# A transformer layer with two experts per token: batch 0's expert results stored in sorted order and gathered, sorted rows read back in two halves

## The chip, the cores and the metric

One Trainium2 chip, one of its cores. The metric is the device time of one execution in microseconds (us). Engines are called by their names or by the profile's letters: TensorE (PE for its matmuls, PEld for its weight loads), VectorE (DVE), ScalarE (ACT), GpSimd (POOL), SyncE (SP), which here issues DMAs and computes the addresses of weight loads. Everything is float32 unless said otherwise.

## The reference

```python
D, H, E, K, DFF = (128, 16, 8, 2, 512)       # x is (2, 512, 128), the context (2, 154, 128)
q = _ln(latents, ...)
x = latents + _mha(q, q, ...)                # self attention, 16 heads of 8
x = x + _mha(_ln(x, ...), _ln(tokens, ...))  # cross attention
h = _ln(x, ln_g, ln_b)                       # the part around the change:
logits = h @ rw.T + rb
vals, idx = jax.lax.top_k(logits, K)         # two experts of eight for each token
gates = jax.nn.softmax(vals, axis=-1)
h1 = gelu(h @ fc1_w[e].T + fc1_b[e])         # for the chosen experts e
eo = h1 @ fc2_w[e].T + fc2_b[e]
out = x + sum over the two picks of gate * eo
```

## The kernel before

Each of the two batches has 512 tokens, in four tiles of 128. An order of steps written out by hand (`ORDER_OF_STEPS`) is walked by every engine: each engine does its own part of each step, in that order, and semaphores tie them together. A step is named kind:number, such as `e1:14`. Attention takes the first 180 us or so. The end of it, for batch 1, overlaps the routing of batch 0.

Routing works by sorting. A token has two picks (expert and gate), so a batch has 1024 rows. Step `place:b` counts on TensorE how many rows come before each, and VectorE turns this into `at`, the place of each pick in the order sorted by expert. Step `scat:b` on GpSimd sends the normalised tokens to `sorted_rows[b]` in memory, by eight indirect DMAs of 128 rows each (four tiles, two picks). Each row carries two more numbers: the place that it comes from (the token's result row) and its expert, so it has 130 numbers. Step `loadx:b` on SyncE reads the 1024 sorted rows back into SBUF as eight tiles of 128 rows (`xs`, which lies in the tile `hidden`), and `xT:2b` and `xT:2b+1` turn four tiles each: four transposes on TensorE into the one bank `ps_x`, then a copy with scale and bias on ScalarE into `xT`.

The experts work in cells. A cell is one sorted tile with one expert; a tile in which experts meet has a cell for each, so 8 + 7 = 15 cells are enough for a batch, and there are 30 (cells 0 to 14 for batch 0, 15 to 29 for batch 1). For cell n, `stage:n` is SyncE's load of the expert's first weights (256 KB, three buffers: it waits until cell n-3 has used its own), `e1:n` is 4 matmuls for hidden activations of 128 x 512 with GELU on ScalarE, `e2:n` is 4 matmuls back to 128 x 128. VectorE copies the result into one of eight slots of `e_out` (which lies in `k_part`, the name in the profile), and `est:n` on GpSimd scatters those 128 rows into `expert_rows[b]` in memory, by a list `to` that VectorE works out in `xT:2b` with eleven small instructions from the numbers that came with the rows; a row that does not belong to the cell's expert goes to a spare place. So after the last scatter the results lie token by token, and `egat:b` reads them back by two plain DMAs into `y_sb` (in `q_part`), VectorE multiplies by the gates and adds to `x_out` in four groups of two instructions, and `store:b` writes the output.

PSUM has three slots (`SLOTS = 3`) that attention's scores, `e1` and `e2` take in turn: use n waits until use n-3 has been read.

Of the kernel before, what the change touches and what calls it, by code (L numbers as in the profile page):

```python
# [5 lines left out]
F32 = mybir.dt.float32  # L6
# [52 lines left out]
ROW = D + 2  # L59
HIDDEN = 3  # L60
# [35 lines left out]
    e1:15 stage:16 est:10 stage:17 est:11-12 e1:16 est:13 stage:18 est:14 e1:17 e2:15-16 stage:19-20 e1:18 e2:17  # L96
# [101 lines left out]
def build(nc, x, ctx_in, w_in, w_rep, w_out, cols, rows, fc1_w, fc2_w, fc2_b, out, sorted_rows, expert_rows):  # L198
    ctx = ExitStack()
    with ctx:  # L200
# [3 lines left out]
        def sem(name):  # L204
# [66 lines left out]
        xs = hidden[:, HIDDEN:].rearrange("p c s -> p (c s)")[:, 0:B * TILES * ROW] \  # L271
            .rearrange("p (b t c) -> p b t c", b=B, t=TILES)
# [18 lines left out]
        at_sum = sb("at_sum", [P, PICKS, QT])  # L291
        at = sb("at", [P, B, PICKS, QT], U32)
        pick_gate = sb("pick_gate", [P, B, PICKS, QT])
# [6 lines left out]
        to = sb("to", [P, B, CELLS], U32)  # L300
# [35 lines left out]
        xs_loaded = [sem(f"xs_loaded{b}") for b in range(B)]  # L336
        e_ready = sem("e_ready")
        staged = [sem(f"staged{k}") for k in range(STAGES)]
        e_sent = [sem(f"e_sent{k}") for k in range(OUT_BUFS)]
        y_loaded = [[sem(f"y_loaded{b}{h}") for h in range(2)] for b in range(B)]  # L340
# [19 lines left out]
        def max_row(row, b, g):  # L360

            pitch = B * G * S
            return bass.AP(tensor=q_tile, offset=row * pitch + (b * G + g) * S,
                           ap=[[32 * pitch, 4], [1, S]]).bitcast(F32)

# [17 lines left out]
        def _(sp):  # L383
# [10 lines left out]
            for step in PLAN:  # L394
# [35 lines left out]
                elif kind == "loadx":  # L430
                    sp.wait_ge(scattered[n], 16 * PICKS * QT)
                    sp.dma_start(xs[:, n], sorted_rows[n].rearrange("(t p) c -> p t c", p=P)).then_inc(xs_loaded[n], 16)
# [13 lines left out]
                elif kind == "egat":  # L446
                    for k in range(OUT_BUFS):
                        sp.wait_ge(e_sent[k], 16 * len(range(k, CELLS * (n + 1), OUT_BUFS)))
                    if n == 0:
                        sp.wait_ge(q_moved[3], 16 * G * len(Q_PARTS))  # L450
                    else:
                        sp.wait_ge(combined, 2)
# [11 lines left out]
        def _(pool):  # L464
# [63 lines left out]
            for step in PLAN:  # L528
# [37 lines left out]
                elif kind == "scat":  # L566
                    pool.wait_ge(placed, n + 1)
                    for t in range(QT):
                        for k in range(PICKS):
                            nc.gpsimd.indirect_dma_start(  # L570
                                sorted_rows[n], bass.IndirectOffsetOnAxis(ap=at[:, n, k, t:t + 1], axis=0),
                                x_rows[:, n, t], None).then_inc(scattered[n], 16)
                elif kind == "est":
                    b, i = n // CELLS, n % CELLS
                    if i == 0:
                        pool.wait_ge(sent_to, b + 1)
                    pool.wait_ge(e_ready, n + 1)
                    nc.gpsimd.indirect_dma_start(  # L578
                        expert_rows[b], bass.IndirectOffsetOnAxis(ap=to[:, b, i:i + 1], axis=0),
# [119 lines left out]
        def _(dve):  # L699
# [11 lines left out]
            for step in PLAN:  # L711
# [137 lines left out]
                elif kind == "place":  # L849
# [12 lines left out]
                    nc.vector.tensor_reduce(at_sum[:, :, :], at_part[:, :, :, :], AX.X, ALU.add)  # L862
# [402 lines left out]
```

## Time and profile before

| | us |
|---|---|
| median of 3 runs | 287.14 |
| lowest and highest | 283.61, 289.28 |
| the profiled execution, its own time | 284.0 |
| its span from the first to the last instruction | 282.0 |
| TensorE busy with matmuls | 240.5 |
| VectorE, ScalarE busy | 170.4, 156.9 |
| GpSimd busy | 88.6 |

The profiled execution lies near the lowest of the timed runs; 2.0 us of its time lie outside its span. Busy times are sums over the whole span. They tell little about this change, which touches the last 100 us; there one must look at which wait ends last in each stretch.

### The profile page before, as it was taken

The numbers are of one execution on the slowest core, as the hardware profiler recorded it, in microseconds if no ns is written. First come the engines' busy times: TensorE is split into PE (matmuls) and PEld (weight loads), VectorE is DVE, ScalarE is ACT, GpSimd is POOL, SyncE is SP. The second block draws the span as 40 slices with busy tenths as digits, with TensorE's granted clock in tenths as the row PEclk, the third lists the DMA queues.
The fourth block names the chain that finished last, engine by engine and source line by source line (L and its number), as shares of the span: only waits on it lengthen the run. The fifth ranks groups of instructions, "written<-read, shape, count | busy, mean of one in ns | idle before, by whom it ended". The sixth has DMA issues, their size and how long they took to land.

```text
span 282.0 us, 5199 instructions
## 1 busy us (share of the span) xinstructions
PE 240.5 (85%) x1486; PEld 135.1 (48%) x1486; DVE 170.4 (60%) x369; ACT 156.9 (56%) x279; POOL 88.6 (31%) x147
## 2 busy tenths in 40 slices
PE   7878797999999989999879869996499994998960
PEld 2434223234334522333423436243398994998950
DVE  3899979799998975657832597631706513114123
ACT  1444345569788867885576213682278563655620
POOL 2531009114002280002120020066104777353540
PEclk9999557799999968999989975799589998899995
DMA  7103031010110022300123100011534556367513
GB/s 240 31 23 89 23 92 42 0 42 5 44 28 0 5 77 56 83 16 5 43 78 77 37 2 2 7 38 49 177 114 140 161 170 207 121 206 242 164 40 112
DMA packets 17899, 21.76 MB, mean 77 GB/s; under 512 B 2869, under 2 KB 10481, under 8 KB 17873
## 3 DMA queue, kind: packets, MB, share of 16 engines
q1 hardware_dynamic: 16113, 17.96, 21.9%
q0 software_dynamic: 1472, 3.03, 3.1%
q10 hardware_dynamic: 288, 0.43, 0.5%
q8 instruction: 14, 0.23, 0.3%
q14 instruction: 12, 0.10, 0.1%
HBM read 13.98 MB, written 3.56 MB: 62 GB/s over the span
## 4 chain that ended last, share of the span: by engine, by line
PE 29%; DMA 9%; DVE 8%; POOL 6%; issue 5%; ACT 1%; SPq 0%; DVEq 0%; ACTq 0%; POOLq 0%
PE ps_r L1176 6%; PE ps_r L1193 5%; POOL sorted_rows L570 5%; PE ps_r L1084 3%; DMA hidden<-sorted_rows 3%; DVE row_max L798 3%; PE ps_x L956 3%; DMA sorted_rows<-x_rows,at 2%; PE ps_r L1055 2%; PE ps_o L1104 2%; PE ps_o L1116 2%; DMA expert_rows<-k_part,to 2%; PE ps_o L1111 2%; DMA fc_stage<-fc_w 1%; DMA q_part<-expert_rows 1%
## 5 line engine op out<-in xcount | busy, mean ns | idle before, releaser
L656 ACT ACTIVATE probs<-ps_r 128x1024 f32<-128x1024 f32 (+1 forms) x88 | 84.2, 986 | 35.0 <-PE ps_r L1084 28.8
L794 DVE TENSOR_REDUCE row_max<-ps_r 128x2 f32<-128x1024 f32 x64 | 75.3, 1220 | 10.6 <-PE ps_r L1044 9.7
L691 ACT ACTIVATE hidden<-ps_r,cols_sb 128x128 f32<-128x128 f32 x120 | 33.6, 378 | 20.1 <-PE ps_r L1176 20.1
L562 POOL CAST max_part<-row_max 128x16 fp32r<-128x16 f32 x16 | 3.2, 200 | 119.3 <-issue 79.0
L578 POOL DMA_INDIRECT expert_rows<-k_part,to x30 | 29.0, 967 | 32.3 <-DVEq L922 28.3
L1104 PE MATMUL ps_o<-probs,v_aug 128*9 128x512 f32 x256 | 37.4, 660 | 0.0
L1084 PE MATMUL ps_r<-q_tile,k_tile 32*128 32x512 f32 x128 | 32.7, 538 | 3.6 <-DVE row_max L794 2.1
L1044 PE MATMUL ps_r<-k_tile,q_tile 32*128 32x512 f32 x128 | 33.5, 536 | 2.4 <-DVE k_tile L758 1.0
L1176 PE MATMUL ps_r<-xT,fc_stage 128*128 (+1 forms) x240 | 33.2, 290 | 1.8 <-issue 0.9
L920 DVE COPY k_part<-ps_r 128x128 f32<-128x128 f32 x30 | 8.7, 291 | 39.6 <-PE ps_r L1193 39.6
L1176 PEld LDWEIGHTS ps_r<-xT,fc_stage 128*128 128x128 f32 x240 | 30.9, 205 | 2.5 <-issue 2.3
L1193 PE MATMUL ps_r<-fc_sb,hidden 128*128 x240 | 31.4, 278 | 0.8 <-ACT hidden L691 0.7
L1193 PEld LDWEIGHTS ps_r<-fc_sb,hidden 128*128 128x128 f32 x240 | 29.2, 194 | 1.3 <-issue 1.2
L798 DVE TENSOR_REDUCE row_max<-ps_r 128x4 f32<-128x616 f32 x32 | 24.0, 795 | 5.9 <-PE ps_r L1055 5.4
L1084 PEld LDWEIGHTS ps_r<-q_tile,k_tile 32*128 32x128 f32 x128 | 13.3, 200 | 24.8 <-issue 21.3
L1044 PEld LDWEIGHTS ps_r<-k_tile,q_tile 32*128 32x128 f32 x128 | 14.3, 210 | 21.9 <-issue 12.1
L570 POOL DMA_INDIRECT sorted_rows<-x_rows,at x16 | 15.6, 975 | 11.9 <-DVE x_rows L867 7.7
L663 ACT ACTIVATE o_raw<-ps_o 128x512 f32<-128x512 f32 x16 | 9.6, 601 | 8.6 <-PE ps_o L1111 3.3
L804 DVE RECIPROCAL o_rden<-ps_x 128x16 f32<-128x16 f32 x16 | 4.1, 255 | 16.2 <-PE ps_x L956 16.0
L1055 PE MATMUL ps_r<-kc_pairs,q_tile 64*128 64x308 f32 x64 | 12.2, 422 | 0.7 <-DVE row_max L798 0.6
L956 PE MATMUL ps_x<-ident,o_raw 128*128 128x128 f32 x64 | 10.2, 281 | 1.9 <-ACT o_raw L663 0.8
L1116 PE MATMUL ps_o<-probs,vc_diag 128*128 128x512 f32 x16 | 10.3, 734 | 0.7 <-ACT probs L656 0.7
(172 smaller groups left out, 269.6 us busy)
## 6 DMA issues: line engine op xcount, KB each, us to landing
fc_stage<-fc_w SPq DMA_DIRECT2D x30, 256.0 KB, 3.3
q_tile<-q_part SPq DMA_DIRECT2D x36, 64.0 KB, 2.1
fc_sb<-fc_w SPq DMA_DIRECT2D x8, 256.0 KB, 3.0
hidden<-sorted_rows SPq DMA_DIRECT2D x2, 520.0 KB, 4.0
q_part<-expert_rows SPq DMA_DIRECT2D x4, 256.0 KB, 3.1
k_tile<-k_part SPq DMA_DIRECT2D x12, 64.0 KB, 2.1
x_sb<-x SPq DMA_DIRECT2D x2, 256.0 KB, 4.5
fc_sb<-w_rep SPq DMA_DIRECT2D x1, 512.0 KB, 5.2
```

Of the source, the lines that this page charges most:

```text
L570: nc.gpsimd.indirect_dma_start(sorted_rows[n], bass.IndirectOffsetOnAxis(ap=at[:, n, k, t:t + 1], axis=0), x_rows[:, n, t], None).then_inc ...
L578: nc.gpsimd.indirect_dma_start(expert_rows[b], bass.IndirectOffsetOnAxis(ap=to[:, b, i:i + 1], axis=0), e_out[:, n % OUT_BUFS], None).then ...
L656: nc.scalar.activation(probs[:, i:i + w], ps_r[:, slot("s", r), 0:w], ACT.Exp, scale=SCALE).then_inc(s_read, 1)
L691: ins = nc.scalar.activation(hidden[:, n % HIDDEN, c * P:c * P + P], ps_r[:, slot("s", r), c // 2, c % 2 * P:c % 2 * P + P], ACT.Gelu, bia ...
L794: nc.vector.tensor_reduce(heads[:, 2 * pair:2 * pair + 2, t], ps_r[:, slot("m", r)], AX.X, ALU.max).then_inc(m_read, 1)
L798: nc.vector.tensor_reduce(heads[:, :, t].rearrange("p (a i) -> p a i", a=2), ps_r[:, slot("m", r), :, 0:2 * T].rearrange("p a (i k) -> p a ...
L956: mm = nc.tensor.transpose(ps_x[0:cols_of, t * P:t * P + P], src(t), ident[:, :])
L1044: mm = nc.tensor.matmul(ps_r[:, to, a], q_tile[rows_j, b, g, t * P:t * P + P], k_tile[rows_j, b, g, :], start=True, stop=True, tile_positi ...
L1084: mm = nc.tensor.matmul(ps_r[:, to, a], keys, q_tile[rows_j, b, g, :], start=True, stop=True, tile_position=(32 * j, 0))
L1104: mm = nc.tensor.matmul(ps_o[32 * j:32 * j + DH + 1, :], v_aug[:, b, c, 4 * g + j], probs[:, region(n) + j], start=first, stop=last, tile_ ...
L1176: mm = nc.tensor.matmul(ps_r[:, to_slot, c // 2, c % 2 * P:c % 2 * P + P], fc1_stage[:, n % STAGES, c * P:c * P + P], place_of, start=True ...
L1193: mm = nc.tensor.matmul(ps_r[:, to_slot, 0, 0:D], hidden[:, n % HIDDEN, c * P:c * P + P], fc2_at[:, bass.ds(weights_from[n] + c * P, P)], ...
```

## The change

Four things are different.

1. The results of batch 0's cells are stored as they are, by fifteen plain DMAs of 64 KB on SyncE (`est:0` to `est:14`), cell after cell in sorted order, each when its copy is ready. `expert_rows[0]` needs no spare place any more.
2. For batch 0, `egat:0` has no reads on SyncE. A new step `pick:0-7` on GpSimd, behind `est:14` and ahead of `e1:17` in the order, waits for all fifteen stores and fetches the rows of each token tile and pick by eight indirect DMAs from memory into `y_sb`. Their list `cell_at` comes from `place:0`: the place of the row plus 128 times its expert.
3. Batch 0's rows carry no extra numbers, so its rows have 128 numbers (`WIDTH`), `placed` is signalled earlier, and the eleven instructions of `xT:0` on VectorE go. Those of batch 1 move from `xT:2` to `xT:3`.
4. The sorted rows of both batches are read back in two halves of four tiles with a semaphore each. `xT` waits for its half, and `e1` at cells 0 and 4 of a batch for the first and the second half's copies, where the first cell waited for both.

```diff
@@ order of steps
-    e1:15 stage:16 est:10 stage:17 est:11-12 e1:16 est:13 stage:18 est:14 e1:17 e2:15-16 stage:19-20 e1:18 e2:17
+    e1:15 stage:16 est:10 stage:17 est:11-12 e1:16 est:13 stage:18 est:14 pick:0-7 e1:17 e2:15-16 stage:19-20 e1:18 e2:17
@@ SyncE
                 elif kind == "loadx":
                     sp.wait_ge(scattered[n], 16 * PICKS * QT)
-                    sp.dma_start(xs[:, n], sorted_rows[n].rearrange("(t p) c -> p t c", p=P)).then_inc(xs_loaded[n], 16)
+                    for h in range(2):
+                        sp.dma_start(xs[n][:, 4 * h:4 * h + 4],
+                                     sorted_rows[n].rearrange("(t p) c -> p t c", p=P)[:, 4 * h:4 * h + 4]) \
+                            .then_inc(xs_loaded[n][h], 16)
...
-                elif kind == "egat":
+                elif kind == "est" and n < CELLS:
+                    sp.wait_ge(e_ready, n + 1)
+                    sp.dma_start(expert_rows[0][n * P:n * P + P], e_out[:, n % OUT_BUFS]) \
+                        .then_inc(cell_stored[n % OUT_BUFS], 16)
+                elif kind == "egat" and n == 1:
@@ GpSimd
                             nc.gpsimd.indirect_dma_start(
                                 sorted_rows[n], bass.IndirectOffsetOnAxis(ap=at[:, n, k, t:t + 1], axis=0),
-                                x_rows[:, n, t], None).then_inc(scattered[n], 16)
+                                x_rows[:, n, t, 0:WIDTH[n]], None).then_inc(scattered[n], 16)
-                elif kind == "est":
+                elif kind == "pick":
+                    t, k = n // PICKS, n % PICKS
+                    if n == 0:
+                        for buf in range(OUT_BUFS):
+                            pool.wait_ge(cell_stored[buf], 16 * len(range(buf, CELLS, OUT_BUFS)))
+                        pool.wait_ge(q_moved[3], 16 * G * len(Q_PARTS))
+                    nc.gpsimd.indirect_dma_start(
+                        y_sb[:, n], None, expert_rows[0],
+                        bass.IndirectOffsetOnAxis(ap=cell_at[:, k, t:t + 1], axis=0)).then_inc(y_loaded[0][n // 4], 16)
+                elif kind == "est" and n >= CELLS:
@@ VectorE
                 elif kind == "xT":
-                    b, half = n // 2, n % 2
-                    if half == 0:
-                        dve.wait_ge(xs_loaded[b], 16)
+                    b = n // 2
+                    if n == 3:
+                        for h in range(2):
+                            dve.wait_ge(xs_loaded[b][h], 16)
...
                     for h in range(2):
-                        dve.wait_ge(y_loaded[n][h], 16)
+                        dve.wait_ge(y_loaded[n][h], 64 if n == 0 else 16)
@@ TensorE
-                    if i == 0:
-                        pe.wait_ge(misc_read, max(MISC_USE["xT", 2 * b], MISC_USE["xT", 2 * b + 1]) + 1)
+                    if i % 4 == 0 and i < TILES:
+                        pe.wait_ge(misc_read, MISC_USE["xT", 2 * b + i // 4] + 1)
```

On GpSimd, from batch 0's first results on, the kernel before has five scatters of results, batch 1's eight scatters of tokens, and 25 scatters of results:

```order
L578 DMA expert_rows<-k_part,to 2944x128 [waits e_ready,sent_to,rstd_ready]
L578 DMA expert_rows<-k_part,to 2944x128 [waits e_ready] x4
L570 DMA sorted_rows<-x_rows,at 1024x130 [waits placed]
L570 DMA sorted_rows<-x_rows,at 1024x130 x7
L578 DMA expert_rows<-k_part,to 2944x128 [waits e_ready] x10
L578 DMA expert_rows<-k_part,to 2944x128 [waits e_ready,sent_to]
L578 DMA expert_rows<-k_part,to 2944x128 [waits e_ready] x14
```

and the changed kernel has, in the same place:

```order
L583 DMA sorted_rows<-x_rows,at 1024x130 [waits placed,rstd_ready]
L583 DMA sorted_rows<-x_rows,at 1024x130 x7
L592 DMA q_part<-expert_rows,cell_at 128x128 [waits cell_stored5,cell_stored4,cell_stored6,cell_stored3,cell_stored7,cell_stored2,q_moved3,cell_stored1,cell_stored0]
L592 DMA q_part<-expert_rows,cell_at 128x128 x7
L600 DMA expert_rows<-k_part,to 2944x128 [waits e_ready,sent_to]
L600 DMA expert_rows<-k_part,to 2944x128 [waits e_ready] x14
```

The fifteen scatters of batch 0 are gone, and between the tokens of batch 1 and its results stand eight gathers, of which the first waits for every store.

On SyncE, from the weight load of cell 21 on (`stage:21`; the row with `s_filled` is its wait), the kernel before has the two reads of batch 0's results:

```order
L440 REGISTER_ALU [waits s_filled]
L440 DMA fc_stage<-fc_w 128x512
L444 REGISTER_ALU x2
L455 DMA q_part<-expert_rows 128x4x128 [waits e_sent5,e_sent4,e_sent6,e_sent3,e_sent7,e_sent2,q_moved3,e_sent1,e_sent0]
L455 DMA q_part<-expert_rows 128x4x128
L440 REGISTER_ALU [waits s_filled]
L440 DMA fc_stage<-fc_w 128x512
```

In the changed kernel those reads are not there; the last stores of batch 0 stand further up, around the weight loads of cells 18 and 19:

```order
L460 DMA expert_rows<-k_part 128x128 [waits e_ready] x3
L452 REGISTER_ALU [waits s_filled]
L452 DMA fc_stage<-fc_w 128x512
L456 REGISTER_ALU x2
L460 DMA expert_rows<-k_part 128x128 [waits e_ready]
L452 REGISTER_ALU [waits s_filled]
L452 DMA fc_stage<-fc_w 128x512
L456 REGISTER_ALU x2
L452 REGISTER_ALU [waits s_filled]
```

The three stores of cells 11 to 13 come ahead of cell 18's load, and the store of cell 14, for which the gathers wait, behind it.

On VectorE, in batch 0's placement, the kernel before signals `placed` at the last of these rows:

```order
L859 SCALAR_TENSOR_TENSOR at_part<-rank,at_all 128x32 x2
L862 TENSOR_REDUCE at_sum<-at_part 128x8
L864 SCALAR_TENSOR_TENSOR at_all<-rank,count_f 128x32
L866 CAST at<-at_sum 128x8
L867 TENSOR_REDUCE x_rows<-at_all 128x4
L868 SCALAR_TENSOR_TENSOR first_cell<-begin,count_f 128x8
```

and the changed one at the second:

```order
L881 SCALAR_TENSOR_TENSOR at_part<-rank,at_all 128x32 x2
L887 TENSOR_REDUCE at<-at_part 128x8
L888 SCALAR_TENSOR_TENSOR at_all<-count_f,at_all 128x32
L891 SCALAR_TENSOR_TENSOR cell_at_part<-rank,at_all 128x32 x2
L895 TENSOR_REDUCE cell_at<-cell_at_part 128x8
L903 SCALAR_TENSOR_TENSOR first_cell<-begin,count_f 128x8
```

The reduction now writes `at` directly; the three rows behind it (`cell_at` for the gathers) follow the signal, ahead of the cell numbers.

## Rows read from the trace of the kernel before

**Rows 1.** The page of the profile: its first line.

```profile
span 282.0 us, 5199 instructions
...
```

**Rows 2.** The chain of waits, 193 to 208 us: start us, us, what.

```profile
...
193.36 2.29 DMA sorted_rows<-x_rows,at
195.66 3.98 DMA hidden<-sorted_rows
199.78 1.10 PE ps_x L956 x4
...
201.73 1.12 PE ps_x L956 x4
...
203.76 4.50 PE ps_r L1176 x24
...
```

**Rows 3.** The chain of waits, 229 to 256 us.

```profile
...
229.11 4.04 DMA sorted_rows<-x_rows,at
233.16 4.12 DMA hidden<-sorted_rows
237.42 0.73 PE ps_x L956 x4
...
252.36 3.87 DMA fc_stage<-fc_w
...
```

**Rows 4.** Stretch, its us; busy PE, PEld, DVE, ACT, POOL; granted clock, DMA share, GB/s.

```profile
...
233.50:237.40 3.90, 0.01 (x1) 0.01 (x1) 0.39 (x2) 0.01 (x1) 2.98 (x4) 1.00 0.80 235
237.40:242.80 5.40, 5.38 (x34) 5.40 (x35) 2.47 (x12) 2.81 (x6) 2.34 (x4) 0.68 0.43 149
242.80:270.00 27.20, 26.36 (x232) 25.86 (x231) 6.36 (x22) 16.91 (x60) 14.20 (x15) 1.00 0.58 181
...
```

**Rows 5.** TensorE in order of time; in brackets the idle time before.

```profile
...
256.36 1.15 PE L1176 MATMUL ps_r<-xT,fc_stage 128*128 x8 [0.84 <-DMA fc_stage<-fc_w]
...
258.25 1.06 PE L1176 MATMUL ps_r<-xT,fc_stage 128*128 x8
...
```

**Rows 6.** GpSimd in order of time.

```profile
...
242.64 0.96 POOL L578 DMA_INDIRECT expert_rows<-k_part,to  x1 [2.45 <-DVEq L922]
243.90 0.96 POOL L578 DMA_INDIRECT expert_rows<-k_part,to  x1 [0.30 <-issue]
...
272.04 0.96 POOL L578 DMA_INDIRECT expert_rows<-k_part,to  x1 [0.32 <-DVEq L922]
```

**Rows 7.** VectorE in order of time.

```profile
...
182.77 0.22 DVE L862 TENSOR_REDUCE at_sum<-at_part 128x8 f32<-128x64 f32 x1
...
183.20 0.18 DVE L867 TENSOR_REDUCE x_rows<-at_all 128x4 f32<-128x32 f32 x1
...
197.51 0.69 DVE L815 TENSOR_TENSOR x_sb<-ps_x,x_sb 128x512 f32<-128x512 f32 x1 [3.11 <-PE ps_x L1131]
...
202.07 0.17 DVE L912 TENSOR_TENSOR to<-to_sum,place_f 128x15 uint32<-128x15 f32 x1
...
255.86 0.61 DVE L928 SCALAR_TENSOR_TENSOR x_sb<-q_part,pick_gate,x_sb 128x128 f32<-128x128 f32 x2
...
257.04 0.29 DVE L920 COPY k_part<-ps_r 128x128 f32<-128x128 f32 x1
...
```

**Rows 8.** DMA issues: times, KB each, median us to landing.

```profile
...
q_tile<-q_part SPq DMA_DIRECT2D x36, 64.0 KB, 2.1
...
q_part<-expert_rows SPq DMA_DIRECT2D x4, 256.0 KB, 3.1
...
expert_rows<-k_part,to POOLq DMA_INDIRECT x30, 2.8
...
```

**Rows 9.** The weight loads' line, 197.4 to 198 us.

```profile
...
L440 SPq DMA_DIRECT2D fc_stage<-fc_w x2: 338/354/370, 197.1 to 197.7; - x2
...
DMA to landing us min/median/max: 4.1/4.1/4.1
```

**Rows 10.** The weight loads' line, 244 to 244.3 us.

```profile
...
L440 SPq DMA_DIRECT2D fc_stage<-fc_w x1: 333/333/333, 244.2 to 244.2; - x1
...
```

More of the change, by code:

```diff
@@ L270, in build @@
         xT = sb("xT", [P, B, TILES + 1, P])
[L271 to L272 removed]
+        spare = hidden[:, HIDDEN:].rearrange("p c s -> p (c s)")
+        xs = [spare[:, TILES * WIDTH[0] * b:TILES * (WIDTH[0] * b + WIDTH[b])].rearrange("p (t c) -> p t c", t=TILES)
+              for b in range(B)]
         e_out = k_part[:, :, :].bitcast(F32).rearrange("p a (k d) -> p (a k) d", d=D)
@@ L335, in build @@
         scattered = [sem(f"scattered{b}") for b in range(B)]
-        xs_loaded = [sem(f"xs_loaded{b}") for b in range(B)]
+        xs_loaded = [[sem(f"xs_loaded{b}{h}") for h in range(2)] for b in range(B)]
         e_ready = sem("e_ready")
@@ L339, in build @@
         e_sent = [sem(f"e_sent{k}") for k in range(OUT_BUFS)]
+        cell_stored = [sem(f"cell_stored{k}") for k in range(OUT_BUFS)]
         y_loaded = [[sem(f"y_loaded{b}{h}") for h in range(2)] for b in range(B)]
@@ L364, in max_row, with sends @@
                            ap=[[32 * pitch, 4], [1, S]]).bitcast(F32)
+        def sends(k, end):
+            return sum(n % OUT_BUFS == k for n in range(CELLS, end))
         def load_words(engine, b):
@@ L861, in _ @@
                     link(ins)
[L862 removed]
                     expert = count_f[:, 0:E].unsqueeze(1).to_broadcast([P, QT, E])
[L864 to L867 removed]
+                    if n == 0:
+                        with nc.allow_low_precision(reason="sums of one whole number under 1024 and zeros"):
+                            nc.vector.tensor_reduce(at[:, n], at_part[:, :, :, :], AX.X, ALU.add).then_inc(placed, 1)
+                        link(nc.vector.scalar_tensor_tensor(out=at_all[:, :, :], in0=expert, scalar=float(P),
+                                                            in1=at_all[:, :, :], op0=ALU.mult, op1=ALU.add))
+                        for k in range(PICKS):
+                            ins = nc.vector.scalar_tensor_tensor(out=cell_at_part[:, k], in0=rank[:, n], scalar=float(k),
+                                                                 in1=at_all[:, :, :], op0=ALU.is_equal, op1=ALU.mult)
+                        link(ins)
+                        with nc.allow_low_precision(reason="sums of one whole number under 2048 and zeros"):
+                            nc.vector.tensor_reduce(cell_at[:, :, :], cell_at_part[:, :, :, :], AX.X, ALU.add)
+                    else:
+                        nc.vector.tensor_reduce(at_sum[:, :, :], at_part[:, :, :, :], AX.X, ALU.add)
+                        link(nc.vector.scalar_tensor_tensor(out=at_all[:, :, :], in0=rank[:, n], scalar=0.0, in1=expert,
+                                                            op0=ALU.is_equal, op1=ALU.mult))
+                        nc.vector.tensor_copy(at[:, n], at_sum[:, :, :])
+                        nc.vector.tensor_reduce(x_rows[:, n, :, D + 1], at_all[:, :, :], AX.X, ALU.add) \
+                            .then_inc(placed, 1)
                     link(nc.vector.scalar_tensor_tensor(out=first_cell[:, :], in0=begin[:, n], scalar=1.0 / P,
```

42 lines of the change are left out of this document (20 added, 22 removed).

## The prediction

> **What bounds the kernel now.** I read the page first: one execution with a span of 282.0 us [rows 1]. Then I read the chain of waits from 183 us on, because everything before the first batch's placement is the same in both kernels. The chain shows three stretches that this change touches.
>
> The first is the hand-over of batch 0 to the experts. The last scatter starts at 193.36 and lands 2.29 us later. The sorted rows are read back in 3.98 us. Two groups of transposes follow at 199.78 and 201.73, and the first expert matmuls only at 203.76 [rows 2].
>
> The second is the same hand-over for batch 1: the last scatter takes 4.04 us to land, the read-back 4.12 us, and TensorE transposes again at 237.42 [rows 3]. TensorE does nothing from 233.5 to 237.4, and its granted clock averages 0.68 in the 5.4 us behind that, where part of the time is at 1.2 GHz and not 2.4 [rows 4].
>
> The third is the run of expert matmuls to 270 us. There TensorE is busy 26.4 of 27.2 us at full clock [rows 4], with one stop: a weight load that SyncE issued at 252.36, behind the two reads of batch 0's results, takes 3.87 us [rows 3], and TensorE waits 0.84 us for it [rows 5]. GpSimd runs along without being late: its last scatter of results starts at 272.04 [rows 6], when the last copy of VectorE has just been made. From there to the end it is 10.0 us, which the change leaves as they are: the same scatter landing, two reads, the combination, the store.
>
> **The change part by part.** I follow times of the profiled execution and say for each how far it moves.
>
> *Placement.* For batch 0, VectorE now signals `placed` after the reduction that stands at 182.77 (0.22 long, so 182.99) instead of after the one at 183.20 (183.38) [rows 7]. GpSimd is idle then, so all of it counts: -0.4 us. The three new VectorE instructions (about 0.2 to 0.3 us each, by the rows just named) come behind the signal and delay only the cell numbers, which SyncE wants some 10 us later: nothing.
>
> *Read-back in halves, batch 0.* The read is issued at 195.27. A 256 KB read in 512-byte rows took 3.1 us as the median of four [rows 8]; the whole took 3.98. So the first half is there at 198.4, and ps_x is free at 198.20, after the addition at 197.51 [rows 7]. Transposes start at 198.4 instead of 199.78: with the 0.4 above, another -1.0. The second group follows 1.95 us behind, as now, at 200.35; its half, issued 0.45 later, has landed by about 199.7. That group ends at 201.5.
>
> *First expert matmul.* It no longer waits for ScalarE's second copy, only for the first. Now it stands 0.9 us behind the end of the second transposes (201.73 + 1.12 = 202.85, against 203.76 [rows 2]). That is -0.9, if the weights are there: their load is issued at 197.1, and the load behind it took 4.1 [rows 9], which gives 201.2. One more DMA issue ahead of it costs about what `placed` gave, so 201.3. The two fit with 0.2 to spare. Sum so far -2.3.
>
> *VectorE's eleven instructions for batch 0's scatter list* disappear (the last ends at 202.24 [rows 7]). VectorE has no waiting customer there; ScalarE and TensorE go by the read-back. Nothing.
>
> *Batch 1.* Its cells and router follow TensorE, so its scatter moves by the same -2.3. Its landing stays at 4.04 in my sum: a weight load that is issued in the same moment keeps that place. The lower bound is the 2.8 of the scatters of results [rows 8], -1.2. The first half of the read-back saves 4.12 - 3.1 = 1.0. VectorE's list for batch 1 moves behind the second transposes and is needed only by scatter 15, much later. Sum -3.3 at the transposes of 237.42. TensorE's idle time ahead of them falls from 3.9 to 2.9 us. Whether the clock then still drops is open: zero in the sum, and at most 0.32 x 5.4 = -1.7 us [rows 4].
>
> *SyncE.* Fifteen stores of 64 KB join its queue, each about as long to issue as the 0.333 us of a weight load [rows 10]. Behind a waiting store stand the weight loads. Each store stands in the order after the step whose copy it needs, and the loads behind it wait for later matmuls anyway, so I cost it at nothing; a store that came late would hand its delay on to the weight loads. The two reads of batch 0's results leave SyncE: the 0.84 us stop at 256.36 goes.
>
> *GpSimd, the step that decides.* It loses fifteen scatters and gains eight gathers, all of which wait for the last of the fifteen stores. That store stands in SyncE's queue behind the weight load that was issued at 244.2 [rows 10]; 3.3 earlier is 240.9, and one issue later 241.35. For the landing of one 64 KB store the nearest rows are 2.1 us (plain, SyncE, 64 KB) and 2.8 (scatters of the same tile to the same buffer) [rows 8]; I take 2.5, since either is equally near. Then 0.25 for the wake-up: the first gather starts at 244.1.
>
> A gather's price on GpSimd is not in the trace. The nearest row is a scatter, which also handles 128 indices of rows of 512 bytes: pitch 243.90 - 242.64 = 1.26 us [rows 6], and I take that, because the work is the same number of descriptors. Bounds: 0.6 (half, should one side of a descriptor be cheap) and 2.5 (twice). All 23 instructions (8 gathers, then the 15 scatters of batch 1, whose first results are there long before) go back to back: the 23rd starts at 244.1 + 22 x 1.26 = **271.8**, against 272.04 now. So of the 3.3 + 0.84 won before, 0.2 is left.
>
> Beside it runs a second chain. VectorE stands at `egat:0` between cells 19 and 20 until the last gather has landed: 244.1 + 7 x 1.26 = 252.9, plus 2.5 = 255.4. Two of the four combinations take 1.2 (from 255.86 to 257.04 [rows 7]), the copy of cell 20 then 0.3: 256.9. TensorE can go on to cell 24 only then, since the score buffer has three slots: 257.0, where it has 258.25 now [rows 5] and would have 258.25 - 3.3 - 0.84 = 254.1 without this wait. It stops for 2.9 us. By this chain the last scatter could go at 272.04 - 1.25 = 270.8, so GpSimd stays the later one by 1.0. Should the clock drop after that stop as it did behind the 3.9 us, the chain is later by up to 1.7 and ends at 272.5, +0.5.
>
> The Trainium skill, DMA: Bandwidth & Descriptors, section "Anatomy of one DMA — SWDGE (gpsimd) path", fits a transfer as 2.0 us plus its bytes over 436 GB/s; as an estimate from that page 64 KB would take 2.15 us. By it the store would land 0.35 sooner and the sum would end at -0.55 instead of -0.2; the scatters' median of 2.8 [rows 8] speaks against it, but they run beside weight loads.
>
> **The sum.** -0.2 against the profiled execution: 284.0 - 0.2 = 283.8 us. The median of the three runs shown is 287.14, 3.1 above that execution, so the forecast in terms of the median is **286.9 us**. Within 2% is about what a measurement of this kernel can tell from no change: 5.7 us.
>
> **The rivals.**
>
> *The gain survives in part.* The store lands in 2.1 (-0.4), batch 1's scatter in 2.8 (-1.2), and the clock stays at 2.4 GHz behind the shorter idle time (-1.7). Each is a bound from above, and they add up on GpSimd's own chain: -0.2 - 3.3 = -3.5, 280.5 in that execution, 283.6 as a median. For it: scatters in a quiet queue land in 2.29 [rows 2]. Against it: the weight load beside batch 1's scatter stays where it is.
>
> *GpSimd is cheap.* If a gather costs 0.6, GpSimd is 5 us earlier and TensorE decides: -3.3 - 0.84 and, with the clock, about -6, so 278 to 280 in that execution and 281 to 283 as a median; with both the clock and the landing it is just over 2% faster. Against it: nothing in the trace shows an indirect transfer below 0.95 us.
>
> *Gathers are dear: slower than before.* The 23 instructions are a chain without a gap, so each us more on a gather counts eight times. At 2.5 us a gather the end moves by 8 x 1.26 = 10 us, to 297. It passes the 2% from 5.9 / 8 = 0.74 us more each, 2.0 us a gather. For it: a gather reads rows from memory at random places, and the next stores of results (cell 23 on) wait for the scatters queued behind. Against it: a scatter has the same indices and takes 1.26 each time.
>
> **How the numbers follow.** My forecast, an end given by GpSimd's block: 0.47, own range 285.5 to 288.5. The gain in part: 0.30, 283 to 285.5, of which 0.02 lies over 2%. GpSimd cheap: 0.12, counted as faster. Gathers dear: 0.11, slower. The range from 281.5 to 291.0 holds the first two, the near end of the third and dear gathers up to 1.8 us, and leaves out about 0.18. Faster 0.14, same 0.75, slower 0.11.
>
> **What the profile of the changed kernel would show.** Transposes of batch 0 near 198.4 and the first expert matmul near 201.5; transposes of batch 1 near 234. A row of 23 indirect transfers on GpSimd from about 244 to 272 with 0.3 us between them, whose first scatter starts about 254. VectorE idle between the two halves of `egat:0`, with a DMA of q_part as releaser, and TensorE stopped near 254 for about 3 us. I am wrong if the gathers' pitch is not 1.26, if they start much before 243, or if TensorE finds its clock at 2.4 GHz throughout.

## The result, and the profile after

| | before | after |
|---|---|---|
| runs | 4 | 4 |
| median, us | 285.38 | 289.3 |
| lowest to highest, us | 281.66 to 289.28 | 285.84 to 291.83 |

The changed kernel is slower: the ratio is 1.0197, with a 95% interval of 1.0123 to 1.0271. Whether it is slower by more than 2% is not settled by these runs. The forecast was 286.9, which is 0.2 us below the median of the three runs known then (287.1). Some executions of every kernel here come out slower than its others, with a lower granted clock: all ratios are of the undisturbed ones, the medians of all.

The profiled execution of the changed kernel, the slowest of its four, took 291.8 us with a span of 290.0, against 282.0 before [rows 1]. Before reading it stage by stage one thing has to be taken out. The first instruction of batch 0's placement on VectorE (`begin_part`) stands here in the kernel before:

```profile
...
181.59 0.23 DVE L853 TENSOR_TENSOR begin_part<-ps_x,lower 128x64 f32<-128x64 f32 x1 [1.96 <-PE ps_x L1158]
...
```

and here in the changed one, with the reduction that now ends with `placed`:

```profile
...
185.32 0.22 DVE L875 TENSOR_TENSOR begin_part<-ps_x,lower 128x64 f32<-128x64 f32 x1 [1.99 <-PE ps_x L1196]
...
186.50 0.22 DVE L887 TENSOR_REDUCE at<-at_part 128x8 uint32<-128x64 f32 x1
...
```

That is 3.73 us later, in front of everything that was changed. The reason is TensorE's clock in attention, where both kernels issue the same instructions. These are the busy times and the granted clock (the third column from the right) of the same stretch, first before and then after:

```profile
...
57.00:71.00 14.00, 13.02 (x90) 4.90 (x88) 13.65 (x17) 11.09 (x15) 4.52 (x29) 1.00 0.08 23
...
```

```profile
...
57.00:71.00 14.00, 13.85 (x62) 3.46 (x60) 8.97 (x12) 6.49 (x9) 4.55 (x29) 0.51 0.07 22
...
```

The clock was 2.4 GHz there in one execution and half of it, 1.2 GHz, in the other; up to 57 us both traces have the same 184 matmuls and the same mean clock, 0.82. The traces of the experiments below have this first instruction at 179.1 to 184.9 us. So I count every time from this instruction, and for the last part from the first transposes of batch 1.

The chain of waits of the changed kernel, to be set beside [rows 2] and [rows 3] (start us, us, what):

```profile
...
196.76 2.23 DMA sorted_rows<-x_rows,at
199.01 2.96 DMA hidden<-sorted_rows
202.11 1.10 PE ps_x L994 x4
...
204.06 1.11 PE ps_x L994 x4
205.18 3.82 PE ps_r L1214 x24
...
230.50 4.26 DMA sorted_rows<-x_rows,at
234.78 2.83 DMA hidden<-sorted_rows
...
257.15 3.94 DMA q_part<-expert_rows,cell_at
...
```

The first half of batch 0's rows takes 2.96 us to be read back. Counted from the placement, the first transposes stand at 16.8 (18.2 before), the first expert matmul at 205.0 - 185.3 = 19.7 (22.2 before), directly behind the second transposes. The last scatter of batch 1's tokens takes 4.26 us to land (4.04 before), the first half of the read-back 2.83, and the transposes of batch 1 start at 52.4 (55.8 before). So 3.4 us are won up to here.

Then TensorE stops, and not where it did in [rows 5]:

```profile
...
237.74 0.71 PE L994 MATMUL ps_x<-ident,hidden 128*128 128x128 f32 x4 [3.33 <-DMA hidden<-sorted_rows]
...
262.83 2.07 PE L1214 MATMUL ps_r<-xT,fc_stage 128*128 x8 [5.25 <-DVE k_part L958]
...
```

It waits 5.25 us for a copy by VectorE. VectorE in the same stretch:

```profile
...
243.23 0.29 DVE L958 COPY k_part<-ps_r 128x128 f32<-128x128 f32 x1 [0.59 <-PE ps_r L1231]
...
253.06 0.29 DVE L958 COPY k_part<-ps_r 128x128 f32<-128x128 f32 x1 [1.50 <-PE ps_r L1231]
255.68 0.61 DVE L966 SCALAR_TENSOR_TENSOR x_sb<-q_part,pick_gate,x_sb 128x128 f32<-128x128 f32 x2 [2.33 <-DMA q_part<-expert_rows,cell_at]
256.33 0.61 DVE L972 SCALAR_TENSOR_TENSOR x_sb<-q_part,pick_gate,x_sb 128x128 f32<-128x128 f32 x2
261.12 0.61 DVE L966 SCALAR_TENSOR_TENSOR x_sb<-q_part,pick_gate,x_sb 128x128 f32<-128x128 f32 x2 [4.17 <-DMA q_part<-expert_rows,cell_at]
261.77 0.61 DVE L972 SCALAR_TENSOR_TENSOR x_sb<-q_part,pick_gate,x_sb 128x128 f32<-128x128 f32 x2
262.30 0.28 DVE L958 COPY k_part<-ps_r 128x128 f32<-128x128 f32 x1
...
```

Behind the copy of cell 19 (253.06) VectorE stands in the combination of batch 0. It waits 2.33 us for the first four gathers, combines (255.68 to 256.94), waits 4.17 us for the last four, combines again, and only then copies cell 20, at 262.30. GpSimd, to be set beside [rows 6]:

```profile
...
221.51 1.10 POOL L583 DMA_INDIRECT sorted_rows<-x_rows,at  x1 [16.65 <-DVE x_rows L901]
248.29 1.00 POOL L592 DMA_INDIRECT q_part<-expert_rows,cell_at  x1 [16.83 <-DMA expert_rows<-k_part]
249.59 0.95 POOL L592 DMA_INDIRECT q_part<-expert_rows,cell_at  x1 [0.30 <-issue]
...
257.15 0.94 POOL L592 DMA_INDIRECT q_part<-expert_rows,cell_at  x1 [0.30 <-issue]
258.40 1.00 POOL L600 DMA_INDIRECT expert_rows<-k_part,to  x1 [0.30 <-issue]
...
279.94 0.96 POOL L600 DMA_INDIRECT expert_rows<-k_part,to  x1 [0.68 <-DVEq L960]
```

The gathers start at 248.29 and go at a pitch of 1.25 to 1.3 us to 257.15; the first scatter of batch 1's results follows at 258.40. The last gather takes 3.94 us to land (the chain above). The others are near it, by the line of all eight:

```profile
...
L592 POOL DMA_INDIRECT q_part<-expert_rows,cell_at x8: 944/946/1000, 248.3 to 257.2; - x8
...
DMA to landing us min/median/max: 3.5/3.7/3.9
```

The fifteen stores on SyncE take 2.8 in the median, as the scatters did [rows 8]:

```profile
...
L460 SPq DMA_DIRECT2D expert_rows<-k_part x15: 319/332/430, 216.4 to 244.7; - x15
...
DMA to landing us min/median/max: 2.0/2.8/4.1
```

Behind the stop the clock falls (columns as in [rows 4]):

```profile
...
257.50:262.80 5.30, 0.07 (x1) 0.00 (x0) 1.43 (x6) 0.07 (x1) 4.08 (x5) 0.93 0.49 147
262.80:269.50 6.70, 6.67 (x34) 6.68 (x35) 0.87 (x3) 1.47 (x5) 4.70 (x6) 0.55 0.35 108
269.50:279.30 9.80, 9.66 (x85) 9.12 (x83) 1.46 (x5) 5.61 (x20) 5.28 (x6) 1.00 0.29 89
...
```

For the 6.7 us from 262.8 the mean is 0.55, mostly 1.2 GHz. From cell 24 to the last scatter it takes 279.94 - 262.83 = 17.1 us; before it was 272.04 - 258.25 = 13.8 [rows 5, 6]. The last scatter stands 94.6 us behind the placement, where the kernel before has 90.4: 7.6 us lost behind the transposes of batch 1, 3.4 won ahead of them, 4.2 us or 1.5% slower.

### The profile page after: what moved, and what is told of

It is laid out like the page before. It is cut to its first block, busy times and chain, and to the rows that moved or that the text cites. A ratio compares the mean times of both kernels' runs of the same rounds, so it can differ in the third digit from the quotient of the medians.

```text
span 290.0 us, 5198 instructions
## 1 busy us (share of the span) xinstructions
PE 246.8 (85%) x1486; PEld 138.6 (48%) x1486; DVE 168.7 (58%) x359; ACT 157.0 (54%) x279; POOL 81.9 (28%) x140
## 3 DMA queue, kind: packets, MB, share of 16 engines
q0 software_dynamic: 1248, 2.57, 2.8%
## 4 chain that ended last, share of the span: by engine, by line
PE 46%; DVE 20%; DMA 10%; POOL 8%; issue 7%; SPq 5%; ACT 4%; DVEq 0%; POOLq 0%; ACTq 0%
PE ps_o L1142 10%; DVE row_max L816 9%; PE ps_r L1122 6%; PE ps_r L1214 5%; PE ps_r L1231 5%; POOL sorted_rows L583 4%; SPq L411 4%; PE ps_r L1082 4%; DVE row_max L820 3%; PE ps_x L994 3%; PE ps_r L1093 2%; DMA sorted_rows<-x_rows,at 2%; POOL q_part L592 2%; DMA hidden<-sorted_rows 2%; PE ps_r L1032 2%
## 5 line engine op out<-in xcount | busy, mean ns | idle before, releaser
L1142 PE MATMUL ps_o<-probs,v_aug 128*9 128x512 f32 x256 | 40.8, 715 | 0.0
L1214 PE MATMUL ps_r<-xT,fc_stage 128*128 (+1 forms) x240 | 34.1, 296 | 5.3 <-DVE k_part L958 5.3
L1082 PE MATMUL ps_r<-k_tile,q_tile 32*128 32x512 f32 x128 | 35.7, 571 | 2.5 <-DVE row_max L816 1.3
L1122 PE MATMUL ps_r<-q_tile,k_tile 32*128 32x512 f32 x128 | 33.9, 557 | 3.5 <-DVE row_max L816 2.4
L1214 PEld LDWEIGHTS ps_r<-xT,fc_stage 128*128 128x128 f32 x240 | 32.0, 211 | 5.6 <-issue 5.4
L1231 PE MATMUL ps_r<-fc_sb,hidden 128*128 x240 | 33.1, 288 | 0.8 <-ACT hidden L713 0.7
L1231 PEld LDWEIGHTS ps_r<-fc_sb,hidden 128*128 128x128 f32 x240 | 30.8, 204 | 1.3 <-issue 1.2
L1082 PEld LDWEIGHTS ps_r<-k_tile,q_tile 32*128 32x128 f32 x128 | 15.0, 221 | 21.6 <-issue 12.2
L600 POOL DMA_INDIRECT expert_rows<-k_part,to x15 | 14.4, 961 | 8.4 <-DVEq L960 6.5
L592 POOL DMA_INDIRECT q_part<-expert_rows,cell_at x8 | 7.7, 959 | 19.0 <-DMA expert_rows<-k_part 16.8
```

The source lines that it names most:

```text
L1082: mm = nc.tensor.matmul(ps_r[:, to, a], q_tile[rows_j, b, g, t * P:t * P + P], k_tile[rows_j, b, g, :], start=True, stop=True, tile_positi ...
L1122: mm = nc.tensor.matmul(ps_r[:, to, a], keys, q_tile[rows_j, b, g, :], start=True, stop=True, tile_position=(32 * j, 0))
L1142: mm = nc.tensor.matmul(ps_o[32 * j:32 * j + DH + 1, :], v_aug[:, b, c, 4 * g + j], probs[:, region(n) + j], start=first, stop=last, tile_ ...
L1214: mm = nc.tensor.matmul(ps_r[:, to_slot, c // 2, c % 2 * P:c % 2 * P + P], fc1_stage[:, n % STAGES, c * P:c * P + P], place_of, start=True ...
L1231: mm = nc.tensor.matmul(ps_r[:, to_slot, 0, 0:D], hidden[:, n % HIDDEN, c * P:c * P + P], fc2_at[:, bass.ds(weights_from[n] + c * P, P)], ...
```

## The experiments

Theory 1 was that the gain at the hand-overs is real, and that VectorE's wait for the gathers and the lower clock behind it take it back and more. Theory 2 was that the halves are worth nothing lasting, or that GpSimd's block itself is the cost; theory 3 that the stores on SyncE delay the weight loads.

| kernel | ratio to before, 95% | median us (before) | last scatter, us behind the first transposes of batch 1 |
|---|---|---|---|
| before | 1 | | 34.6 |
| changed | 1.020 [1.012, 1.027] | 289.3 (285.4) | 42.2 |
| halves alone | 0.983 [0.978, 0.987] | 279.9 (284.9) | 34.7 |
| halves, reads earlier | 0.983 [0.974, 0.991] | 281.4 (283.9) | 34.3 |
| combination late | 1.003 [0.999, 1.007] | 286.0 (284.9) | 37.0 |
| TensorE kept busy | 1.013 [1.004, 1.021] | 289.0 (284.9) | 39.9 |
| plain reads, no gathers | 0.989 [0.983, 0.995] | 283.0 (284.9) | 35.0 |
| combination early | 1.028 [1.020, 1.037] | 290.6 (283.9) | 44.5 |
| gathers, no halves | 1.028 [1.019, 1.037] | 291.0 (283.9) | 42.0 |

The last column is read from one execution each.

### The halves alone

```diff
 (the kernel before)
-                    sp.dma_start(xs[:, n], sorted_rows[n].rearrange("(t p) c -> p t c", p=P)).then_inc(xs_loaded[n], 16)
+                    for h in range(2):
+                        sp.dma_start(xs[:, n, 4 * h:4 * h + 4],
+                                     sorted_rows[n].rearrange("(t p) c -> p t c", p=P)[:, 4 * h:4 * h + 4]) \
+                            .then_inc(xs_loaded[n][h], 16)
...
-                    if half == 0:
-                        dve.wait_ge(xs_loaded[b], 16)
+                    if half == 1:
+                        for h in range(2):
+                            dve.wait_ge(xs_loaded[b][h], 16)
...
-                    if i == 0:
-                        pe.wait_ge(misc_read, max(MISC_USE["xT", 2 * b], MISC_USE["xT", 2 * b + 1]) + 1)
+                    if i % 4 == 0 and i < TILES:
+                        pe.wait_ge(misc_read, MISC_USE["xT", 2 * b + i // 4] + 1)
```

> The kernel before with only the fourth part of the change: the sorted rows read back in two halves, and the first expert matmul waiting for the first half's copy alone. Times are counted from VectorE's first instruction of batch 0's placement (181.59 in the kernel before, 185.32 in the changed one), because attention ahead of it varies from run to run. Theory 1 (the hand-overs gain, and VectorE's wait for the gathers gives it back): first transposes of batch 0 at 17 us, first expert matmul at 20, first transposes of batch 1 at 52.5 to 53, last scatter of results at 87 where the kernel before has 90.4; ratio to the kernel before 0.985 to 0.99. Theory 2 (the halves are worth nothing lasting, something later takes it): last scatter at 90, ratio 1.00.

The ratio is 0.983. TensorE in its trace, and below it GpSimd's last scatter of results:

```profile
...
235.77 0.63 PE L960 MATMUL ps_x<-ident,hidden 128*128 128x128 f32 x4 [3.14 <-DMA hidden<-sorted_rows]
...
254.75 1.15 PE L1180 MATMUL ps_r<-xT,fc_stage 128*128 x8 [1.05 <-DMA fc_stage<-fc_w]
...
```

```profile
...
270.43 0.96 POOL L581 DMA_INDIRECT expert_rows<-k_part,to  x1 [0.32 <-DVEq L926]
```

Its placement starts at 182.9, so the transposes of batch 1 stand at 52.9 and the last scatter at 87.5 (expected 87, and 90.4 before). The stop of [rows 5] is still there, 1.05 us, for a weight load behind the two reads. Theory 2 in its first form is out: this part is worth 1.7%, and nothing later takes it.

### The combination late

```diff
-... stage:21-22 egat:0 stage:23 ... e2:24 store:0 e1:26 ... e1:27 e2:26 est:23 ... stage:29 e1:29
+... stage:21-22 stage:23 ... e2:24 e1:26 ... e1:27 e2:26 egat:0 est:23 ... stage:29 store:0 e1:29
```

> The changed kernel with VectorE's combination of batch 0 moved six cells later in the order, behind the copy of cell 26, and the store of the output behind the last weight load. The gathers stay where they are. Theory 1 (the loss is VectorE standing at the combination until the last gather has landed, which keeps the copy of cell 20 and so TensorE waiting for 5.25 us, and the lower clock behind that): no stop of TensorE above 1 us after the transposes of batch 1; GpSimd's block of 23 indirect DMAs then sets the end, last scatter at 63 + 22 x 1.26 = 91 us from the placement, where the changed kernel has 94.6 and the kernel before 90.4; ratio to the kernel before about 1.00. Theory 2 (GpSimd's block itself costs it, because copies of cells 23 and later wait for their slots): the stop only moves, last scatter at 94 or later, ratio 1.015 to 1.02.

The ratio is 1.003. TensorE has no stop above 0.35 us from the transposes of batch 1 to its last expert matmul. GpSimd now runs without a gap, from the first gather to the last scatter:

```profile
...
250.56 1.00 POOL L592 DMA_INDIRECT q_part<-expert_rows,cell_at  x1 [15.42 <-DMA expert_rows<-k_part]
...
260.61 1.00 POOL L600 DMA_INDIRECT expert_rows<-k_part,to  x1 [0.30 <-issue]
...
278.44 0.96 POOL L600 DMA_INDIRECT expert_rows<-k_part,to  x1 [0.31 <-issue]
```

278.44 - 250.56 = 27.9 us, the 22 x 1.26 of the sum. VectorE has made its last copy well before that, and one earlier copy waited for its slot to be sent:

```profile
...
264.45 0.29 DVE L958 COPY k_part<-ps_r 128x128 f32<-128x128 f32 x1 [2.07 <-DMA expert_rows<-k_part,to]
...
274.14 0.29 DVE L958 COPY k_part<-ps_r 128x128 f32<-128x128 f32 x1 [1.34 <-PE ps_r L1231]
...
```

So theory 1 is right about the stop: from the first gather to the last scatter it takes 27.9 us, where the changed kernel takes 31.7 (279.94 - 248.29). And the second form of theory 2 is right about what then remains: GpSimd's last scatter starts 4.0 us behind the end of VectorE's last copy (274.43). GpSimd's block is the next bound, hidden behind the stop in the changed kernel. From the placement the last scatter stands at 93.6 us, not at the expected 91. That is near the 94 of theory 2, but the delay lies ahead of the gathers: the first transposes of batch 0 stand at 19.8 here, where the changed kernel has 16.8, behind the end of batch 1's attention, which the edit does not touch.

The last column of the table shows only 2.4 us more than with the halves alone. In this one execution the clock did not fall behind the transposes of batch 1 (1.00 in the 5.6 us behind them, where the changed kernel has 0.68 in 5.3), and the first gather stands 9.1 us behind them, not 10.6 as in the changed kernel. With those 1.4 us it would be 3.8. By the ratios the two kernels are 5.7 us apart; the rest, about 2 us, is near the width of the two intervals, and no row explains it.

### TensorE kept busy in the stop

```diff
-... e2:21 stage:26 ...
+... e2:21 warm:26 stage:26 ...     # 26 matmuls of 512 columns into ps_x, not used
```

> The changed kernel with 26 more matmuls of 512 columns (bf16, into the free bank ps_x, their result unused) on TensorE between the second matmuls of cell 21 and the first of cell 24, where it stops for 5.25 us. 26 of them are about 5.5 us at full clock. Theory 1 with the clock as part of the loss: cell 24 starts when it did, about 77.5 us from the placement, but at full clock; the last scatter comes 3.3 us sooner, at 91.3; ratio to the kernel before 1.005 to 1.01. If the clock is no part of it, the last scatter stays at 94.6 and the ratio at 1.02.

The ratio is 1.013, and it rests on two of its six runs. TensorE in its trace, and then busy times with the clock:

```profile
...
252.76 5.78 PE L1019 MATMUL ps_x<-ones_bf 128*128 128x512 bf16 x26
258.38 1.05 PE L1214 MATMUL ps_r<-xT,fc_stage 128*128 x8
...
```

```profile
...
258.40:271.00 12.60, 12.47 (x111) 12.29 (x110) 2.05 (x7) 6.97 (x24) 8.74 (x10) 1.00 0.41 127
...
```

The extra matmuls fill the stop, and a bit more: cell 24 starts at 78.5 us from the placement, 1.0 later than expected, and so the last scatter stands at 92.6, not 91.3. Behind it the clock stays at 1.00, and from cell 24 to the last scatter it takes 14.1 us (92.6 - 78.5) where the changed kernel takes 17.1. So in the execution shown 3.0 us of the loss are the lower clock behind the stop. This size varies: two kernels below that stop as long, the gathers without the halves (5.77 us) and the one with two more gathers (5.42 us), take 16.2 and 15.6 us for the same stretch, 2.1 and 1.5 more than 14.1. In the total 0.7% came back, 2.0 us, inside the two intervals' width; that the clock is part of the loss is shown by the traces.

### Plain reads in place of the gathers

```diff
-... est:14 pick:0-7 e1:17 ...
+... est:14 e1:17 ...
+                elif kind == "egat" and n == 0:     # on SyncE, as in the kernel before
+                    for buf in range(OUT_BUFS):
+                        sp.wait_ge(cell_stored[buf], 16 * len(range(buf, CELLS, OUT_BUFS)))
+                    ...
+                    for h in range(2):
+                        sp.dma_start(y_sb[:, 4 * h:4 * h + 4], rows_of[:, 4 * h:4 * h + 4]).then_inc(y_loaded[n][h], 16)
```

> The changed kernel without the eight gathers: batch 0's results are stored by the fifteen plain DMAs, and the first 1024 rows are read back by two plain DMAs on SyncE at the place where the kernel before has them. It leaves out putting the rows in token order, so batch 0's output is not the reference's. Theory 1 (gathers, and VectorE's wait for them, are the whole loss): no stop of TensorE above 1.5 us, last scatter at 86 to 87 us from the placement, ratio 0.98 to 0.99. Theory 3 (the stores on SyncE delay weight loads): TensorE waits for fc_stage in several places, last scatter at 89 or later, ratio 1.00 or more.

The ratio is 0.989. The stop is 1.04 us, for a weight load as with the halves alone, and the last scatter stands at 87.2 from the placement. TensorE waits for no weight load that it does not wait for with the halves alone. Theory 3 is out as the cause of the loss, which comes with the gathers: in the trace the fifteen stores cost nothing. The ratio lies 0.6% above that of the halves alone, and the two intervals overlap, so a cost of a microsecond or two is not excluded.

### The combination early

```diff
-... e1:18 e2:17 est:15 ... stage:21-22 egat:0 stage:23 ...
+... e1:18 e2:17 egat:0 est:15 ... stage:21-22 stage:23 ...
```

> The changed kernel with VectorE's combination of batch 0 two cells earlier in the order (behind the copy of cell 17, not of 19). The gathers stay. If VectorE's wait behind the last gather is what stops TensorE, TensorE stops at cell 21 in place of cell 24, with 4.5 us of matmuls more on the far side of the stop: a stop of about 9.7 us, last scatter 46.7 us after the first transposes of batch 1 where the changed kernel has 42.2, ratio to the kernel before 1.035. If the gathers' traffic or GpSimd's queue is the cost, nothing changes: 42.2 and 1.015 to 1.02.

TensorE's longest stop:

```profile
...
255.99 3.78 PE L1214 MATMUL ps_r<-xT,fc_stage 128*128 x16 [8.55 <-DVE k_part L958]
...
```

It is 8.55 us (expected 9.7), at the first matmuls of cell 21, and the last scatter stands at 44.5, not 46.7: the direction and most of the size. GpSimd issues the gathers as in the changed kernel, 10.6 us behind the first transposes of batch 1 and at the same pitch, so it is the place of VectorE's wait that moves the stop.

The gathers do not land as in the changed kernel. The first four take 3.3 to 3.5 us. SyncE, whose next weight load waits for a cell's matmuls, issues none between 246.70 and the landing of the last gather, and the last four gathers take 2.6 to 2.8, by their line, and the last one 2.57 in the chain:

```profile
...
246.70 0.33 SPq L452 DMA_DIRECT2D fc_stage<-fc_w  x1
...
L592 POOL DMA_INDIRECT q_part<-expert_rows,cell_at x4: 941/944/1002, 247.9 to 251.7; - x4
...
DMA to landing us min/median/max: 2.6/2.6/2.8
...
251.69 2.57 DMA q_part<-expert_rows,cell_at
...
```

The DMA engines' share from the last gather's issue to its landing, here and below it in the changed kernel (second column from the right):

```profile
...
251.70:254.30 2.60, 0.00 (x0) 0.00 (x0) 0.02 (x1) 0.00 (x0) 1.99 (x3) 0.50 0.21 50
...
257.15:261.10 3.95, 0.42 (x4) 0.23 (x3) 0.00 (x0) 0.42 (x2) 3.03 (x4) 1.00 0.62 185
...
```

So the last gather landed in 2.57 us at a DMA share of 0.21 and in 3.94 at 0.62. The stop fell 1.15 us short of the expected 9.7, and these 1.4 us cover that. TensorE stood still in the one stretch and not in the other, too, so the weight loads are not isolated as the cause.

### The gathers without the halves

```diff
 (the changed kernel)
-                    for h in range(2):
-                        sp.dma_start(xs[n][:, 4 * h:4 * h + 4], ...).then_inc(xs_loaded[n][h], 16)
+                    sp.dma_start(xs[n], sorted_rows[n].rearrange("(t p) c -> p t c", p=P)).then_inc(xs_loaded[n][0], 16)
...
-                    if i % 4 == 0 and i < TILES:
-                        pe.wait_ge(misc_read, MISC_USE["xT", 2 * b + i // 4] + 1)
+                    if i == 0:
+                        pe.wait_ge(misc_read, max(MISC_USE["xT", 2 * b], MISC_USE["xT", 2 * b + 1]) + 1)
```

> The changed kernel without its fourth part: the sorted rows are read back in one piece and the first expert matmul waits for both copies. If the two parts add up, the ratio to the kernel before is that of the changed kernel over that of the halves alone, 1.0197 / 0.983 = 1.037; first expert matmul 22 us after the placement as in the kernel before, last scatter 42 after the first transposes of batch 1. If the halves had only moved the wait to the gathers (the gathers start when they start), the ratio would stay at 1.02.

```profile
...
261.36 2.07 PE L1210 MATMUL ps_r<-xT,fc_stage 128*128 x8 [5.77 <-DVE k_part L954]
...
```

The stop is 5.77 us, 0.5 longer (the last gather took 4.8 us to land), and the last scatter stands 98.5 us behind the placement, 3.9 later than in the changed kernel. The ratio is 1.028, and its interval, 1.019 to 1.037, reaches both the 1.037 expected of plain addition and the 1.02 of its rival. The trace speaks for addition: the gathers start 3.9 us later from the placement, and with them all that follows.

### The halves, with the reads of batch 0's results earlier

```diff
 (the halves alone)
-... stage:19-20 e1:18 ...
+... stage:19-20 yload:0 e1:18 ...   # SyncE's part of egat:0; VectorE's stays
```

> The kernel before with the halves, and with SyncE's two reads of batch 0's results moved ahead of the weight load of cell 21, in a step of their own; VectorE's combination stays where it was. The stop of 1.05 us that TensorE made in the run with the halves alone, for a weight load behind those reads, should go. Theory 1: last scatter of results 33.6 us after the first transposes of batch 1, where the halves alone have 34.7; ratio to the kernel before 0.978 to 0.982 and 0.996 of the halves alone. Rival: the reads then compete with the weight loads of cells 19 and 20, and the stop moves there: 34.7, ratio as with the halves alone, 0.983.

```profile
...
251.60 2.30 PE L1180 MATMUL ps_r<-xT,fc_stage 128*128 x16 [0.44 <-DMA fc_stage<-fc_w]
...
```

The rival was nearer. The stop moves ahead of cell 21 and shrinks to 0.44 us, the last scatter comes 0.35 us sooner, and the ratio is the same 0.983. This and the halves alone are the fastest kernels here.

### A gather ahead of the cells' steady traffic

```diff
-... xT:0-1 e1:0-2 ...
+... xT:0-1 probe:0 e1:0-2 ...
+                elif kind == "probe":               # GpSimd
+                    ...
+                    for m in range(2):
+                        nc.gpsimd.indirect_dma_start(
+                            y_sb[:, m], None, sorted_rows[0],
+                            bass.IndirectOffsetOnAxis(ap=at[:, 0, m, 0:1], axis=0)).then_inc(probed[m], 16)
+                        pool.wait_ge(probed[m], 16)
```

> The changed kernel with two more gathers of 128 rows of 512 bytes, from batch 0's sorted rows in memory into y_sb (overwritten later), each waited for, right behind the read-back of batch 0, where at most the first three weight loads are under way. They measure how long a gather takes to land away from the steady traffic of the cells. If the 3.7 us of the eight gathers is the traffic beside them, these land in 2.2 to 2.6 us as a scatter does there; if it is the gather itself, in 3.4 us or more. The rest of the kernel may shift a little, and its total is not what is asked.

The second of the two gathers, by its line:

```profile
...
L592 POOL DMA_INDIRECT q_part<-sorted_rows,at x1: 947/947/947, 205.6 to 205.6; - x1
...
DMA to landing us min/median/max: 4.0/4.0/4.0
```

It landed in 4.0 us, the first in 3.9. By the expectation this would make the long landing the gather's own. The run does not show that, because it was not as quiet as meant. SyncE issued weight loads while both gathers were under way:

```profile
...
203.22 2.05 SPq L453 DMA_DIRECT2D fc_stage<-fc_w  x2
...
206.02 3.45 SPq L453 DMA_DIRECT2D fc_stage<-fc_w  x2
...
```

The first gather was issued at 201.45, the second at 205.59. And with the combination early, four gathers beside which no weight load was issued landed in 2.6 to 2.8 us. So the traffic beside a gather is very likely part of its landing, and most of what the prediction lacked. It is not all of the 3.9 here: from 201.4 to 203.0 the DMA engines' share was 0.00, with the first gather already issued. What it waited for stays open.

## Why the prediction was wrong, point by point

**Right, within 0.2 us:** the hand-overs as a whole. First expert matmul 2.5 us earlier than before from the placement (predicted 2.3), transposes of batch 1 3.4 earlier (3.3). The first transposes of batch 0 came 1.4 earlier, as summed. For batch 1 there was luck in it: the last scatter took 0.2 us longer to land than carried, the half read 0.3 less, and the two cancel. The question left open there, whether the clock still drops behind the shorter wait, is answered by 0.68, the same mean as before. The halves alone measured 0.983.

**Right:** a gather's price on GpSimd (1.25 to 1.3, taken as 1.26), the stores on SyncE at nothing, the stop of TensorE at cell 24 behind `egat:0`, and GpSimd's 23 indirect DMAs as a chain of 27.7 us, which is visible only once the stop is gone.

**Mis-sized, the term that carried it: the gathers' landing and the stop that follows from it.** I gave the last gather 2.5 us to land, from rows of a plain transfer and of scatters. It took 3.94, with weight loads under way beside it; 2.57 is what it took with the combination early, where none was issued. The first gather also started later behind its release than I took: the last store, issued at 244.71 behind the copy at 243.23, landed by about 247.3, and the gather started at 248.29, 1.0 us later and not 0.25. The store itself was issued 0.4 us sooner than predicted. Together the last gather had landed 75.8 us behind the placement, not 73.8, so cell 24 started at 77.5 and not 75.4, and the stop was 5.25 us long and not 2.9.

The Trainium skill, DMA: Bandwidth & Descriptors, "Anatomy of one DMA — SWDGE (gpsimd) path", fits a DMA issued by GpSimd as 2.0 us plus its bytes over 436 GB/s, an estimate of 2.15 us for 64 KB. The prediction set it beside a store that SyncE issued; that store took 2.59 us, and all fifteen 2.8 in the median. For the gathers, which GpSimd does issue, the estimate would have made the error larger: they measured 3.5 to 3.9, and the measurement decides.

**Mis-sized: the clock.** I carried zero in the sum and 1.7 us as the bound, from the one fall behind 3.9 us of idleness in [rows 4]. Behind the 5.25 us its mean was 0.55 over 6.7 us, which is about 6 us at the lower level, against 0.68 over 5.4 and about 3.5 us in [rows 4]. The run with TensorE kept busy prices it at 3.0 in this execution; two others with such a stop lost 2.1 and 1.5.

**The step that failed through these: "GpSimd stays the later one by 1.0".** The chain VectorE to TensorE ended 4.4 us behind the time at which I had GpSimd end (94.6 against 271.8 - 181.6 = 90.2 us behind the placement) and set the end. The mechanism was in the prediction, as its second chain and with the fall of the clock at +0.5; its terms were too small, by 2.1 for the stop's end and by 3.3 behind it (3.0 of them the clock), and I had let GpSimd's chain decide. The forecast of 0.2 us less became 4.2 us more in the traces and 2.0% more in the runs.

None of the rivals was this one. "Gathers are dear" priced the instruction on GpSimd, which was not dear; the cost lay in the time from issue to landing, with all of VectorE's later work behind it in program order.

## What to carry to other kernels

When a plain read is replaced by gathers, count the time until the last one has landed, from a gather's own row or with a wide bound (here 2.6 to 4.8 us, by what ran beside it), and ask which engine stands there in its program order and what it would do for others meanwhile. A wait that stops TensorE costs the stop and the lower clock behind it. A change that joins a gain and a loss should be taken apart: here the two reads in halves alone are worth 1.7%, and the gathers take more than twice that away.

## What the runs showed of the hardware

A gather of 128 rows of 512 bytes from memory into SBUF landed in 3.3 to 4.8 us with weight loads issued beside it, and in 2.6 to 2.8 us with none (the last four gathers of the combination early). A scatter of such rows into memory landed in 2.2 to 2.3 us when little else was under way, and in 2.2 to 4.5 us, 2.8 in the median, beside the weight loads of the kernel before. GpSimd's time for the instruction was the same, 0.94 to 1.0 us.

The first indirect DMA on GpSimd after a long time without one started later and took longer. In the changed kernel batch 1's first scatter of tokens started 0.78 us after the end of the reduction that releases it (220.55 + 0.18 to 221.51) and took 1.10, and the first gather started 1.0 us after its release; in the kernel before, with scatters of results just ahead, that first scatter took 0.95 and started 0.28 after its release (220.00 to 220.28). Whether it is the idle time, or the further semaphores that the instruction waits for in the changed kernel, no run separates.
